# One of two multiplies of the lower one-hots moved from VectorE to GpSimd

### What does this kernel compute?

```python
q = (xn @ w_q.T).reshape(b, n, 2, h, kd).transpose(2, 0, 1, 3, 4)
sim = jnp.einsum('pbnhd,hkpd->pbnhk', q, keys)          # h = 8, nk = 32
s, i = jax.lax.top_k(sim, k)                            # k = 8
...
scores, pk = jax.lax.top_k(all_scores, k)
idx = jnp.take_along_axis(all_idx, pk, axis=-1)         # 64 experts per token, of 1024
w_down = key_in[idx]
w_up = key_out[idx]
o = jnp.einsum('bnd,bnhkd->bnhk', inputs, w_down)
o = jax.nn.gelu(o, approximate=False) * jax.nn.softmax(scores, axis=-1)
return jnp.einsum('bnhk,bnhkd->bnd', o, w_up)
```

### Which lines change?

The product of `oh` and `w2` is computed by GpSimd in a loop of its own at the end of its program, for each pair, once `oh` and `w2` are there and the buffer of `Bm` is free. VectorE keeps the product with `w1`. A new semaphore `b2_ok` tells TensorE that the second half is there, and VectorE that `oh` may be written again.

```diff
+        oh_ok, b2_ok = sem("oh_ok"), sem("b2_ok")
...
@@ GpSimd
             weight_rest(OG - 2)
             weights(OG - 1)
             weight_rest(OG - 1)
+            for p in range(OWN // 2):
+                pool.wait_ge(oh_ok, p + 1)
+                pool.wait_ge(w_ok, p // 2 + 1)
+                wait(pool, p_ps, 4 * (p - 1))
+                pool.tensor_tensor(Bm[p % 2][:, :, 1], oh, w2[:, p].rearrange("p (u k) -> p u k", k=PACK).unsqueeze(2)
+                                   .broadcast_to([P, P // PACK, LO, PACK]), ALU.mult).then_inc(b2_ok, 1)
@@ TensorE, place(n)
                 wait(pe, b_ok, p + 1)
+                wait(pe, b2_ok, p + 1)
@@ VectorE, lo_ones(p)
                 wait(dve, b_ok, p)
+                wait(dve, b2_ok, p)
@@ VectorE, lo_hots(p)
-                for part, w in enumerate((w1, w2)):
-                    last = dve.tensor_tensor(Bm[p % 2][:, :, part], oh, each_lo(w[:, p]), ALU.mult)
-                last.then_inc(b_ok, 1)
+                dve.tensor_tensor(Bm[p % 2][:, :, 0], oh, each_lo(w1[:, p]), ALU.mult).then_inc(b_ok, 1)
```

More of the change, by code:

```diff
@@ L291, in gated_block @@
         poolc = sem("poolc")
-        oh_ok = sem("oh_ok")
+        oh_ok, b2_ok = sem("oh_ok"), sem("b2_ok")
         sim_half, sim_half_sb = sem("sim_half"), sem("sim_half_sb")
```

### What did one profiled run look like?

The page is one execution under the profiler, slowest core; times in us unless marked ns, Lnnn a source line. Parts: engine busy times, 40 slices in busy tenths (PEclk is TensorE's granted clock), DMA queues, the critical chain, the costliest instruction groups (busy, mean ns, idle before and its releaser), DMA issues.

```text
span 433.9 us, 15069 instructions; the slowest of 8 cores (428.2 to 433.9 us)
## 1 busy us (share of the span) xinstructions
PE 344.0 (79%) x5686; PEld 283.1 (65%) x5686; DVE 379.3 (87%) x1318; ACT 264.1 (61%) x565; POOL 236.6 (55%) x483
## 2 busy tenths in 40 slices
PE   0456999999999999999999998989885032659985
PEld 0224777878878878887887887778452032548885
DVE  4546978999999999999999989996799999999962
ACT  2145979989988988988988986664745101312110
POOL 4951647797798987787787766215114634100000
PEclk9995989999999999999999999999998565657669
DMA  6547653653654554653453433600000000000000
GB/s 162 143 103 191 177 141 110 183 127 107 191 121 108 156 167 98 194 138 105 157 113 108 135 102 84 224 2 2 2 1 1 1 1 2 2 3 3 15 14 26
DMA packets 54487, 40.33 MB, mean 93 GB/s; under 512 B 7440, under 2 KB 46352, under 8 KB 54416
## 3 DMA queue, kind: packets, MB, share of 16 engines
q1 hardware_dynamic: 54416, 39.38, 34.2%
HBM read 29.92 MB, written 9.18 MB: 90 GB/s over the span
## 4 chain that ended last, share of the span: by engine, by line
PE 34%; DVE 30%; ACT 19%; issue 11%; DMA 3%; POOL 2%; SPq 1%; ACTq 0%; DVEq 0%; POOLq 0%
PE PS L950 7%; PE PS L962 7%; ACT AR L787 6%; DVE A L1354 5%; DVE AR L1429 5%; ACT AR L730 4%; PE PS L974 4%; PE PS L892 4%; ACT AR L782 4%; DVE AR L1265 3%; DVE AR L1288 3%; DVE AR L1416 3%; PE PS L934 2%; PE PS L1122 2%; PE PS L900 2%
## 5 line engine op out<-in xcount | busy, mean ns | idle before, releaser
L782 ACT ACTIVATE AR<-PS 128x512 f32<-128x512 f32 x128 | 69.8, 596 | 39.5 <-PE PS L950 38.9
L1288 DVE TENSOR_REDUCE AR<-PS 128x16 f32<-128x1024 f32 x64 | 77.6, 1212 | 10.2 <-PE PS L940 10.1
L1265 DVE TENSOR_TENSOR AR<-PS,AR 128x512 f32<-128x512 f32 x128 | 82.4, 686 | 2.2
L962 PE MATMUL PS<-AR 128*64 128x18 f32 x2048 | 71.5, 212 | 12.6 <-ACT AR L782 6.5
L962 PEld LDWEIGHTS PS<-AR 128*64 128x64 f32 x2048 | 66.0, 138 | 17.7 <-ACT AR L782 11.1
L787 ACT ACTIVATE AR<-AR 128x512 f32<-128x512 f32 x128 | 73.7, 632 | 0.0
L950 PE MATMUL PS<-idf,AR 128*128 128x128 f32 x512 | 68.2, 277 | 0.0
L950 PEld LDWEIGHTS PS<-idf,AR 128*128 128x128 f32 x512 | 59.2, 143 | 0.1
L525 POOL TENSOR_SCALAR AR<-X,ln_mean,ln_rstd 128x128 f32<-128x128 f32 x112 | 48.9, 449 | 1.6
L1354 DVE TENSOR_TENSOR A<-AR,iota 128x4096 f16<-128x4096 f16 x16 | 36.9, 2308 | 0.0
L869 ACT ACTIVATE AR<-PS 128x512 f16<-128x512 f32 x16 | 9.4, 596 | 41.4 <-PE PS L1103 41.4
(11 more groups left out here) (145 smaller groups left out, 750.5 us busy)
## 6 DMA issues: line engine op xcount, KB each, us to landing
AR<-k_d SPq DMA_DIRECT2D x96, 64.0 KB, 3.0
AR<-q_d SPq DMA_DIRECT2D x96, 64.0 KB, 3.5
X<-in_x SPq DMA_DIRECT2D x8, 512.0 KB, 6.9
AR<-in_ctx_T SPq DMA_DIRECT2D x16, 256.0 KB, 5.5
AR<-in_mask_T SPq DMA_DIRECT2D x8, 512.0 KB, 4.8
k_d<-AR SPq DMA_DIRECT2D x16, 256.0 KB, 2.3
q_d<-AR SPq DMA_DIRECT2D x16, 256.0 KB, 2.5
AR<-kpos_d SPq DMA_DIRECT2D x16, 128.0 KB, 3.9
```

The source lines that it names most:

```text
L782: act.activation(e_sb[:, 512 * n:512 * n + 512], PS[:, 5 + n, :], ACT.Copy).then_inc(e_T_sb, 1)
L962: last = pe.matmul(PS[64 * c:64 * c + 64, 7, 18 * p:18 * p + 18], ET[i % 2][:, p, 64 * c:64 * c + 64], Vt[g % VBUFS][:, t, c, p], start=Tr ...
L1265: dve.tensor_tensor(E[i % 2][:, hs, :], PS[:, 3 + n, :].rearrange("p (h k) -> p h k", k=S), rows(smax[:, hs], S), ALU.subtract).then_inc(s ...
L1288: dve.tensor_reduce(smax, PS[:, 3:5, :].rearrange("p b (h k) -> p (b h) k", k=S), AX.X, ALU.max).then_inc(max_ok, 1)
```

### What were the times without the change?

| What | Before |
|---|---|
| Median of 3 runs | 438.81 us |
| Profiled execution, span of its slowest core | 435.73 us, 433.9 us |
| Busy share of PE, DVE, ACT, POOL | 79%, 87%, 61%, 55% |
| Chain that ended last, by engine | PE 34%, DVE 30%, ACT 19%, issue 11%, POOL 2% |
| High one-hots, VectorE, x16 (line 1354) | 36.9 us busy, 0.0 us idle before them |
| Window 380 to 390 us | DVE 10.00 us busy, PE 5.01 us, ACT 1.79 us, POOL 0.00 us |
| Window 400 to 410 us | DVE 9.96 us busy, PE 8.79 us, ACT 1.19 us, POOL 0.00 us |
| Window 420 to 433.9 us | DVE 2.25 us busy, PE 9.48 us, ACT 0.60 us, POOL 0.00 us |
| TensorE's granted clock in these three windows | 0.50, 0.66, 0.91 |

### What was predicted before the run?

VectorE was taken to set the pace of the expert stage. Four pairs each losing 1.3 us make 5.2 us, taken as 5.0 us, which gave 443.8 us, with a range of 440.5 to 447.0.

### What happened to the run time?

The kernel now needs 1.0% more time.

The kernel became slower: 444.06 us median in 6 runs (441.16 to 444.36) against 437.98 us before in 6 runs (437.04 to 439.64). The ratio is 1.0105, with a 95% interval of 1.0071 to 1.0138, which on 438 us is 3.1 to 6.0 us.

A forecast was written before the change was run, and what follows sets the result against it.

The forecast's parts named there:

- VectorE sets the pace: Expert stage: VectorE builds one-hots without a pause over its last 54 us; work taken off it there shortens the kernel.
- The two exclude each other: Expert stage: each GpSimd multiply stops VectorE's f16 work for about 1.95 us, the other engine waiting to its end.
- two places of the trace before: High one-hot at 366.91 took 2.71 us, not 2.28; GpSimd's subtraction until 373.57 and VectorE's split until 373.65 ended together.
- The sum: Four pairs in the expert stage: 1.95 us stopped against 0.64 us saved, 1.3 us lost each, 5.2 us, taken as 5.0.
- one allowance: Expert stage: a multiply beside a weighing, which reads PSUM and may not be stopped, would hide 0.6 us of it.
- VectorE's f16 work: Expert stage: the VectorE work that each GpSimd multiply was said to stop, for about 1.95 us.
- The late start of pair 0: Pair 0's multiply comes only after GpSimd's subtraction ends at 373.57, TensorE placing from 371; VectorE's 1.3 us loss covers most.
- The rival: Expert stage: GpSimd's multiply and VectorE's one-hots interleave without loss, up to 2.6 us gained, 436.3 us; faster by over 0.5%: 0.08.

### Why was the prediction right?

The prediction was 443.8 us (440.5 to 447.0) with 0.82 for slower by over 0.5%; the kernel took 444.06 us against 437.98 us before, ratio 1.0105 (1.0071 to 1.0138).

**The main cause.** GpSimd's multiply and VectorE's instructions on SBUF exclude each other. VectorE sets the pace of the expert stage, and each of the four moved multiplies stops it for 1.74 us, while it saves it 0.60 us. With the same four multiplies on GpSimd beside the unchanged kernel, on tiles that nobody reads, the kernel took 446.70 us against 438.14 us, and VectorE's stretch from the start of the expert stage to its last high one-hot grew from 52.26 to 59.21 us, 6.95 us. With VectorE's second multiply left out and nothing put in its place, the stretch was 49.85 us, 2.41 us less. Together this is 4.54 us; the change made 56.79 - 52.26 = 4.53 us.

**VectorE sets the pace: right.** The durations of its single instructions give 3 x 1.74 + 1.75 - 4 x 0.60 = 4.57 us, and its stretch grew by 4.53 us. It has no idle time before the 16 high one-hots before or after the change.

**The two exclude each other: right.** The prediction read it from two places of the trace before, where a GpSimd instruction and a VectorE one side by side took 0.4 to 0.8 us too long. In the second place both ended together; in the first the one-hot ended at 369.62 us, over 2 us after GpSimd, since it had its own work still to do. That is the form in which three of the four stops came. After the change three high one-hots took 4.02 us instead of 2.28, and a split of 256 elements 1.96 us instead of 0.21. The Trainium skill states this in "SBUF — State Buffer", section "Who interferes with whom": a VectorE instruction with two SBUF inputs contends with a GpSimd instruction that reads SBUF, the lock on the shared pair of ports is exclusive, and the order of issue decides who blocks. The trace agrees in both orders: GpSimd's multiply took 1.92 us when it came first and 2.43 us when it came 0.04 us behind a low multiply of VectorE.

**The sum: right by two sizes that were both a little high, and one allowance that was not needed.** The prediction took 1.95 us for a stop, the whole length of GpSimd's instruction; it was 1.74 us, though the instruction itself took 1.92 us, close to the estimate. It took 0.64 us for the saving, the length of the record of one multiply; it was 0.60 us, for the records of neighbours overlap. So 1.3 us per pair was 1.14 us. It then took off 0.2 us in case a multiply should run beside a weighing, which reads PSUM; none did, as GpSimd comes in directly behind the low one-hots of each later pair and beside the split in the first, so whether a weighing would be stopped is not shown. Forecast 5.0 us, measured on the stretch 4.5 us. That 443.8 us lies so close to the median of 444.06 us is partly luck: it is 5.0 us on a median of 438.81 us in 3 runs, where 6 runs gave 437.98. The medians are 6.1 us apart, and the ratio's interval allows 3.1 to 6.0 us.

**"VectorE's f16 work" is stopped: the wrong description.** The prediction named the type. The stopped split works on uint16 with one input. The type doesn't decide it: with four fills of 2.23 us, which read nothing, on GpSimd beside the unchanged kernel, the f16 low multiplies and one-hots kept 0.64 and 2.28 us, and only the two splits in the first pair were stopped, 2.09 us in all; that kernel took 440.95 us, ratio 1.0029 (0.9985 to 1.0074). "SBUF — State Buffer" of the Trainium skill, section "Who interferes with whom", says that a GpSimd instruction which only writes doesn't contend with VectorE's second input, while a tensor-scalar in a 2-port mode does contend with GpSimd. Both were seen here, if the split ran in such a mode, which the trace doesn't name.

**The late start of pair 0 is covered: right.** The prediction had VectorE's own loss cover most of the time by which TensorE begins the first pair later. TensorE began to place only at 378.55 us, 5.0 us after it was free to, when GpSimd's first product was there. Still it had folded the first two units by 381.39 us, 1.4 us before VectorE came to its first weighing at 382.81, and VectorE didn't wait. With the waits and signals of the change alone, and all arithmetic left on VectorE, TensorE waited 1.29 us in the first pair, the stretch was 52.26 us as before, and the kernel took 439.82 us, ratio 1.0023 (0.9971 to 1.0076). So nothing of the loss on VectorE's stretch is in the hand-over, and what follows the stretch was 15.15 us after the change against 15.56 before.

**The rival: wrong.** It had the two engines interleave without loss, at 436.3 us. Its 2.6 us off 438.8 us make 436.2 us. Without the stops the time would have been near that: 436.88 us with the second multiply left out.

### What carries over to other kernels?

Before work goes from VectorE to an idle GpSimd, look whether both will read SBUF at the same time: idle GpSimd is then not free capacity. Where VectorE sets the pace, the move pays only if GpSimd stops it for less time than it saves. Here it was stopped 1.74 us for 0.60 us saved. In a trace the cost has no wait of its own: compare the duration of neighbouring instructions of the same form (4.02 against 2.28 us), and see whether a GpSimd instruction ran at the long one's start. They end together only where the stopped one is short.

### What did the runs show of the hardware that was not expected?

The stop is proportional to the elements and shorter than the instruction: GpSimd's multiply of 1024 elements took 1.92 us and stopped VectorE 1.74 us, that of 512 elements 1.06 us and 0.87 us. So VectorE lost 1.70 ns per element, and about 0.19 us of each instruction cost it nothing. "SBUF — State Buffer" of the Trainium skill, section "Who interferes with whom", says of VectorE's 2-port modes that whoever issues first has the shared pair for the whole instruction. These runs measure VectorE's lost time and not the lock: whether the pair is free during the 0.19 us, or VectorE's own start lies under it, is not shown.

A GpSimd fill of 2.23 us (128x2560 f16) ran beside f16 one-hots and multiplies without a change of either, and added 2.1 us to two splits that together took 0.8 us in the kernel before. The smallest instruction was hit the hardest, for the stop is as long as GpSimd's work and not as its own.
